# A small fp32 product between Z's two batches, and one stretch for x's transposes, bias rows and first S

### What does this kernel compute?

```python
h = jnp.maximum(_layernorm(x, axis=-1), 0.0)          # (16, 512, 128)
x0 = h
h = jnp.einsum('bnd,ed->bne', x0, fc_in_w) + fc_in_b
alph = sigmoid(alpha_train)[:, None]
w_eff = w * clip(d, 0.0, 1.0) @ w.T
for _ in range(8):                                     # dt = 1/8
    ax = jnp.einsum('nm,bmd->bnd', adj, h)
    f = alph * 0.5 * (ax - h) + h @ w_eff - h + x0
    h = h + dt * f
return x + h
```

### What does the change do?

The first S, the bias rows and both batches of x's transposes stand in one stretch behind the square, and `fr(1)` stands between Z's batches. The bias rows use the other ps_tp bank and are copied by VectorE instead of ScalarE. Step 0 uses its four banks in another order and waits for L2T's low parts one by one. VectorE adds the second R product into C, and three more powers of R, after Z's first low part. ScalarE makes the third L2T high part ahead of the second first-S high part, and Z's high part ahead of x's. GpSimd waits for 18 instead of 21 operations on C.

```diff
@@ -40,7 +40,7 @@
 WARM_UP = 25
 FILL_R = (5, 5, 1)
 
-FR_READ = (11, 21)
+FR_READ = (11, 18)
 C_COMPLETE = 24
 ODD = (5, 3, 1)
 E_MOST = 1e20
@@ -145,11 +145,11 @@
         ps_acc = banks("ps_acc", T)
         ps_st = banks("ps_st", 2)
         ps_tp = banks("ps_tp", 2)
-        ps_step = [[ps_acc[2], ps_acc[3], ps_st[0], ps_st[1]], [ps_tp[0], ps_tp[1], ps_acc[0], ps_acc[1]]]
+        ps_step = [[ps_st[1], ps_acc[2], ps_acc[3], ps_st[0]], [ps_tp[0], ps_tp[1], ps_acc[0], ps_acc[1]]]
         ps_fr = [ps_tp[0], ps_tp[1]]
         ps_x0T = [ps_st[0], ps_st[1]]
         ps_q = ps_step[1]
-        ps_b = ps_tp[0]
+        ps_b = ps_tp[1]
         ps_z = [ps_st[0], ps_acc[0]]
 
 
@@ -348,11 +348,6 @@
 
                 act.wait_ge(S_set, T * s + t + 1)
                 nc.scalar.activation(S_hi[(s + 1) % 2][:, t], S[:, t], ACT.Copy).then_inc(S_hi_set, 1)
-
-            def b_rows_whole():
-
-                act.wait_ge(b_rowsT_done, 1)
-                nc.scalar.activation(b_rowsT[:], ps_b[0:GIANT, 0:2 * P], ACT.Copy).then_inc(b_rowsT_set, 1)
 
             column_to_rows()
             act.wait_ge(R_done, 3)
@@ -381,17 +376,16 @@
             ins.then_inc(normed1_set, 1)
             x0_high(0)
             x0T_whole(0)
-            b_rows_whole()
             x0T_whole(1)
             x0_high(1)
             l2_high(0)
             first_s_high(0)
             l2_high(1)
+            l2_high(2)
             first_s_high(1)
-            l2_high(2)
             l2_high(3)
+            z_high(0)
             x0T_high(0)
-            z_high(0)
             x0T_high(1)
             z_high(1)
             act.wait_ge(G_set, 16)
@@ -432,7 +426,7 @@
             def fr(n):
 
                 if n:
-                    pe.wait_ge(R_set, 4)
+                    pe.wait_ge(S4_set, NB)
                 else:
                     pe.wait_ge(fc_in, 16)
                 nc.tensor.matmul(ps_fr[n][:], fc_sb, R[:, 1 + 4 * n:5 + 4 * n, :], start=True, stop=True).then_inc(FR_done, 1)
@@ -491,9 +485,10 @@
 
                 pe.wait_ge(fcT_in, 16)
                 pe.wait_ge(x0T_set, b + 1)
-                pe.wait_ge(C_chain, FR_READ[b])
-                if b == 0:
+                if b:
                     pe.wait_ge(b_rowsT_set, 1)
+                else:
+                    pe.wait_ge(C_chain, FR_READ[0])
                 for t in range(T):
                     ins = nc.tensor.matmul(ps_tp[b][:, t * D:(t + 1) * D], x0T[:, b, t * P:(t + 1) * P], fcT, start=True, stop=True)
                 ins.then_inc(S4_done, 1)
@@ -501,7 +496,7 @@
             def b_power_rows():
 
                 pe.wait_ge(b_scaled_set, 1)
-                pe.wait_ge(C_chain, FR_READ[0])
+                pe.wait_ge(R_set, 4)
                 nc.tensor.matmul(ps_b[0:GIANT, 0:P], b_scaled[:, 0, :], ident[:], start=True, stop=True)
                 nc.tensor.matmul(ps_b[0:GIANT, P:2 * P], b_scaled[:, 1, :], R[:, GIANT, :], start=True,
                                  stop=True).then_inc(b_rowsT_done, 1)
@@ -535,15 +530,17 @@
                 def split(m):
                     if s:
                         pe.wait_ge(S_lo_set, T * (s - 1) + m + 1)
-                    elif m == 0:
+                    else:
                         pe.wait_ge(S4_lo_set, NB)
-                        pe.wait_ge(L2T_lo_set, T)
+                        pe.wait_ge(L2T_lo_set, m + 1)
 
                 def bank_free(n):
-                    if s == 0 and n == 2:
+                    if s == 0 and n == 0:
+                        pe.wait_ge(x0T_set, NB)
+                    elif s == 0 and n < T - 1:
+                        pe.wait_ge(L2T_lo_set, n + 2)
+                    elif s == 0:
                         pe.wait_ge(Z_lo_set, 1)
-                    elif s == 0 and n == 3:
-                        pe.wait_ge(x0T_set, NB)
                     elif s == 1:
                         pe.wait_ge(q_set, T + n + 1)
                     elif s >= 2:
@@ -583,12 +580,12 @@
             for m in range(T):
                 l2_last(m)
             transpose_x0(0)
-            fr(1)
+            transpose_x0(1)
             b_power_rows()
-            transpose_x0(1)
             first_s(0)
             first_s(1)
             make_z(0)
+            fr(1)
             make_z(1)
             step(0)
             pe.wait_ge(C_lo_set, 1)
@@ -705,6 +702,11 @@
                 dve.wait_ge(S_hi_set, T * s + t + 1)
                 n = (s + 1) % 2
                 lo_part(S_lo[n][:, t], S[:, t], S_hi[n][:, t]).then_inc(S_lo_set, 1)
+
+            def b_rows_whole():
+
+                dve.wait_ge(b_rowsT_done, 1)
+                nc.vector.tensor_scalar(b_rowsT[:], ps_b[0:GIANT, 0:2 * P], 1.0, None, ALU.mult).then_inc(b_rowsT_set, 1)
 
             def r_terms(k, *powers):
 
@@ -802,9 +804,9 @@
             dve.wait_ge(rstd_set, 1)
             normalize(0)
             b_times_r(1, GIANT)
-            add_c(in_turn(r_terms(0, 3, 4), r_terms(2, 3, 4), r_terms(4, 3)) + r_terms(0, 5))
-            add_fr(1)
             x0_low(0)
+            b_rows_whole()
+            add_c(in_turn(r_terms(0, 3), r_terms(2, 3), r_terms(4, 3)))
             first_s(0)
             x0_low(1)
             first_s(1)
@@ -815,7 +817,8 @@
             l2_low(2)
             l2_low(3)
             z_low(0)
-            add_c(r_terms(2, 5) + r_terms(0, 6, 7))
+            add_fr(1)
+            add_c(in_turn(r_terms(0, 4, 5, 6, 7), r_terms(2, 4, 5)))
             assert added[0] == C_COMPLETE
             x0T_low(0)
             dve.wait_ge(C_hi_set, 1)
```

### What did one profiled run look like?

How to read it: one execution, slowest core, us unless ns; L and a number is a source line. 1 busy time by engine, 2 the same in 40 slices (tenths; PEclk the granted TensorE clock), 3 DMA queues, 4 the chain that set the end, 5 groups by cost and what they waited for, 6 DMA issues and landing times.

```text
span 66.0 us, 1141 instructions; the slowest of 8 cores (65.2 to 66.0 us)
## 1 busy us (share of the span) xinstructions
PE 62.3 (94%) x392; PEld 54.0 (82%) x392; DVE 47.3 (72%) x130; ACT 29.2 (44%) x62; POOL 23.1 (35%) x60
## 2 busy tenths in 40 slices
PE   5999999999999999999999999999999999999910
PEld 5987568888884798889998888888999999999900
DVE  0267499999897969999499839988574932960730
ACT  5590799085673489967980001212022610620000
POOL 4460063291008888888700003647150000000000
PEclk9999999999999999999999999999999999999999
DMA  0697999400000006200000000000000000000242
GB/s 0 196 93 238 315 275 328 145 0 0 10 5 0 5 5 231 84 0 0 5 0 10 0 0 0 0 0 0 0 0 0 0 0 10 0 0 0 73 166 79
DMA packets 2754, 3.75 MB, mean 57 GB/s; under 512 B 308, under 2 KB 1852, under 8 KB 2748
## 3 DMA queue, kind: packets, MB, share of 16 engines
q1 hardware_dynamic: 2748, 3.68, 18.8%
HBM read 3.15 MB, written 0.53 MB: 56 GB/s over the span
## 4 chain that ended last, share of the span: by engine, by line
PE 94%; DVE 1%; issue 0%
PE ps_acc L418 10%; PE ps_acc L420 10%; PE ps_acc L419 10%; PE ps_acc L424 6%; PE ps_tp L418 6%; PE ps_tp L420 6%; PE ps_tp L419 6%; PE ps_acc L454 6%; PE ps_st L418 4%; PE ps_st L420 4%; PE ps_acc L459 4%; PE ps_st L419 4%; PE ps_acc L462 4%; PE ps_tp L429 4%; PE ps_tp L498 3%; PE ps_tp L438 3%
## 5 line engine op out<-in xcount | busy, mean ns | idle before, releaser
L350 ACT ACTIVATE S_hi<-S 128x256 fp32r<-128x256 f32 x12 | 5.0, 418 | 19.1 <-DVE S L702 19.1
L419 PE MATMUL ps_acc<-S_lo,L2T_hi 128*128 128x256 f32 x32 | 8.8, 276 | 0.0
L420 PE MATMUL ps_acc<-S_hi,L2T_lo 128*128 128x256 f32 x32 | 8.8, 276 | 0.0
L418 PE MATMUL ps_acc<-S_hi,L2T_hi 128*128 128x256 f32 x32 | 8.8, 276 | 0.0
L609 DVE TENSOR_TENSOR S_lo<-S,S_hi 128x256 fp32r<-128x256 f32 (+1 forms) x14 | 6.7, 477 | 0.4
L419 PEld LDWEIGHTS ps_acc<-S_lo,L2T_hi 128*128 128x128 f32 x32 | 6.0, 188 | 0.0
L418 PEld LDWEIGHTS ps_acc<-S_hi,L2T_hi 128*128 128x128 f32 x32 | 6.0, 188 | 0.0
L420 PEld LDWEIGHTS ps_acc<-S_hi,L2T_lo 128*128 128x128 f32 x32 | 6.0, 188 | 0.0
L287 POOL TENSOR_SCALAR gated_q<-q,gate 128x256 f32<-128x256 f32 x4 | 1.9, 478 | 11.0 <-DVE q L692 11.0
L424 PE MATMUL ps_acc<-const-bfloat16-1.0 128*128 128x128 bf16 x36 | 4.5, 308 | 0.8 <-PEq L878 0.8
L250 POOL TENSOR_TENSOR odd<-odd,odd_term 128x128 f32<-128x128 f32 x9 | 4.8, 528 | 0.8
(11 more groups left out here) (157 smaller groups left out, 175.7 us busy)
## 6 DMA issues: line engine op xcount, KB each, us to landing
N_sb<-inputs SPq DMA_DIRECT2D x4, 192.0 KB, 5.8
NT_sb<-inputs SPq DMA_DIRECT2D x3, 256.0 KB, 6.0
xs<-inputs SPq DMA_DIRECT2D x2, 256.0 KB, 6.4
G<-b_kept SPq DMA_DIRECT2D x1, 512.0 KB, 3.9
out<-y SPq DMA_DIRECT2D x4, 128.0 KB, 2.0
N_sb<-inputs SPq DMA_DIRECT2D x1, 256.0 KB, 2.7
mats<-inputs SPq DMA_DIRECT2D x2, 64.0 KB, 5.6
cols<-inputs SPq DMA_DIRECT2D x1, 67.0 KB, 2.1
```

Of the source, the lines that this page charges most:

```text
L350: nc.scalar.activation(S_hi[(s + 1) % 2][:, t], S[:, t], ACT.Copy).then_inc(S_hi_set, 1)
L418: nc.tensor.matmul(o, a[0], b[0], start=start, stop=False)
L419: nc.tensor.matmul(o, a[0], b[1], start=False, stop=False)
L420: return nc.tensor.matmul(o, a[1], b[0], start=False, stop=stop)
```

### How long did it take before?

| | |
|---|---|
| time, median of 3 (lowest, highest) | 68.4 us (68.21, 68.55) |
| the profiled execution's own time | 67.86 us |
| its span, slowest core (all cores) | 66.0 us (65.2 to 66.0) |
| granted TensorE clock | 1.0 on seven cores, 0.994 on core 7 |
| busy: TensorE, VectorE, ScalarE, GpSimd | 94%, 72%, 44%, 35% |
| TensorE's share of the chain that ended last | 94% |
| first of the q products starts | 35.54 us |

### What did the forecast say?

TensorE was taken to set the time, with 94% of the chain that ended last; no TensorE work goes away, only gaps. 68.4 - 0.35 = 68.05 us, range 67.7 to 68.4.

### What happened to the run time?

New time over old: 0.990, so faster.

The kernel takes 67.53 us (median of 6, 67.43 to 67.76) against 68.32 us before (median of 6, 67.71 to 68.55): ratio 0.990, 95% interval 0.986 to 0.994. Repeated beside other kernels it took 67.35 us (median of 4) against 68.18, ratio 0.989 (0.986 to 0.992).

The account below looks back on a forecast made before the run.

Parts of the forecast that it names:

- The side: Whole kernel: predicted to end faster than before, chance 0.52, against 0.41 for within half a per cent and 0.07 for slower.
- I count 0.35 us of the 0.46 as gained: TensorE's small products: excess of batch 1's transposes, first bias-row product and first S is 0.46 us, 0.35 of it gained.
- the excess of the transposes: x's transposes on TensorE: batch 1, behind the bias rows, took 0.58 us against 0.44 for batch 0, 0.14 too much.
- its 0.09 us: First bias-row product on TensorE: took 0.31 us against 0.22 for the second, 0.09 too much.
- the start-up cost of this product: Small 4-column bias-row product: still has some start-up cost, so only 0.35 of the 0.46 us counts as gained.
- The wait named for the first S: First S waits for ScalarE's bias-row copy, ended at 22.45: 1.99 us for 16 passes against 1.76, 0.23 too much.
- The slower side: VectorE holds up the step's or C's low parts about 0.5 us more than is gained: 68.6 us; slower, chance 0.07.
- C itself came in time: q products want C about 0.4 us sooner; VectorE has three microseconds in hand, moved C terms add about 0.6 us.

### Why was the prediction wrong?

The forecast was 68.05 us with a range of 67.7 to 68.4, from 0.35 us gained in gaps between TensorE's small products. The side was right, but by luck: the reason given for it gives back about 0.1 us on some cores and costs up to 0.5 us on others. The size was not right (67.53 and 67.35 us in two measurements).

**The main cause, which the forecast left out.** Before, step 0's first product waited for all four low parts of L2T, and the last of them ended only 0.2 to 0.4 us ahead of it. On some cores TensorE then ran steps 0 to 3 at 117.8 instead of 113.6 ns a pass, at an unchanged granted clock of 1.0: 0.82 us over 192 passes. I call such cores slow-paced. Two of the sixteen profiled cores of the kernel before did; that it is so in most executions is read from the spans alone. One such core of eight is enough, as the slowest sets the time. Two parts of the change remove this, and each does so alone: the low part now ends 1.3 us ahead, and step 0 waits for the low parts one by one. With the second fc-R product moved alone, one wait for all low parts but a lead of more than 1 us, none of eight cores was slow-paced. Step 0's banks and waits alone took the kernel from 68.18 to 67.57 us (ratio 0.993) with no stage shortened; the kernel after with its last low part 0.1 to 0.3 us ahead of step 0 and one wait for all took 68.25 us and had slow-paced cores again, though it keeps the new order of banks, so that the order is not what helps. Executions with a core of 66.2 us or more: 34 of 46 before, none of 10 after, 8 of 10 with the low part late.

**"I count 0.35 us of the 0.46 as gained": this step failed.** It counted the excess time of three small pieces: batch 1's transposes, the first bias-row product and the first S. The stretch from x's first transpose to step 0 went from 9.88 to 9.80 us. Only the excess of the transposes went (0.15 us). The first bias-row product, 4 columns wide, took 0.31 us also behind transposes, so its 0.09 us belongs to the product and not to the order. The forecast left 0.11 us of the 0.46 for the start-up cost of this product; 0.31 us stayed, 0.09 in it and 0.22 in the first S behind it.

**The wait named for the first S was real, and removing it gained nothing.** The excess was put down to ScalarE's copy of the bias rows. In all forty profiled cores in which ScalarE makes this copy, the first S's first weight load starts 0.11 to 0.12 us after the copy ends, also where the second fc-R product stands between the two. So the load did wait. With the copy moved to VectorE and waited for only by batch 1 it does not, and the first S still took 1.98 instead of 1.99 us. Pass by pass, the last fifteen take 0.112 us each in both kernels and the first takes 0.31. In the new order the first S stands behind the 4-column bias rows, and what stands there is about 0.15 to 0.2 us longer in every order tried: the transposes 0.58 us instead of 0.44, the second fc-R product 1.07 instead of 0.86. The change took this cost from the transposes and gave it to the first S. What makes it is open.

**Missed: Z's passes became a little slower**, from 2.75 and 2.73 to 2.78 and 2.77 us for twelve. For the first batch this is scatter between cores: core 7 had 2.77 us before, core 4 has 2.74 after. The second batch's 0.04 us is there on every core whenever the second fc-R product stands between the batches; it takes back a part of the 0.15 us, and why is open.

**Missed: a new wait.** The forecast asked only whether VectorE would be late behind the stretch. The bias rows come 0.42 us sooner after the square and need sums that end with VectorE's layer norm, by way of GpSimd. On four of eight profiled cores this cost 0.15 to 0.56 us, and in the second profile 0.1 us on one. With the second fc-R product moved alone it struck five of eight (stretches of 10.09 to 10.39 us), and the kernel gained nothing measurable (ratio 0.999, 0.995 to 1.002) though no profiled core was slow-paced.

**The slower side** was to come from VectorE holding up the low parts. They are earlier, not later: the additions into C that stood in front of them now stand behind. C itself came in time, as forecast: on core 0 VectorE began its first low part 2.55 us ahead of the first q product, against 2.86 before. The price of this side was also added up wrong: 0.5 us more than is gained, on 68.4 us, makes 68.9, not 68.6.

**What the chosen profile could and could not show.** The profiled execution of before took 67.86 us, below the median of 68.4, and none of its cores was slow-paced. What it did show is the small lead. On its slowest core:

```profile
28.16 1.40 DVE L615 SCALAR_TENSOR_TENSOR L2T_lo<-ps_acc,gate,L2T_hi 128x512 fp32r<-128x512 f32 x2
29.94 0.28 PE L418 MATMUL ps_acc<-S_hi,L2T_hi 128*128 128x256 f32 x1
```

The last low part ended at 29.56 and step 0 began at 29.94. I read a wait that ends before the engine is free as costing nothing.

What stays open: why some cores fall into the slow pace and others with the same lead do not. In the traces in which step 0 waits once for all low parts, 5 of the 23 cores with a lead under 0.35 us were slow-paced, none of the 9 with 0.35 to 0.41 us, and none of the 8 with over 1 us. Whether the rest of the gain beyond the 0.7% of banks and waits is the 0.1 us of the stretch and something else is not settled either: the intervals (0.989 to 0.997 and 0.986 to 0.992) overlap.

### What carries over to other kernels?

A wait that is met a few tenths of a microsecond before its engine needs it need not be free when a long train of equal products follows. Here a full microsecond of lead removed the cost, and so did splitting the wait so that the first product waits only for what it reads. On eight cores look at the spans of all cores in several executions before trusting one profile: a median core that stands still beside a slowest core that moves points to something that strikes single cores. When a small product is moved up, follow its inputs back through the other engines on the core where they come last, and ask which product will then stand behind it: the gap there may move along instead of going away.

### What did the hardware show that I had not expected?

TensorE has two steady paces for the same 256-column products with a weight load each: 113.6 and 117.8 ns from start to start, granted clock 1.0 and engine busy throughout in both, and a core that enters step 0 in the slow one is still in it in steps 1 to 3, although the 512-column q products, 11.15 and 11.16 us, lie between. The Trainium skill's page "TensorE: Matmul & The Clock Gate", section "Back-to-back issue gap", gives N / 2.4 + 2.5 ns for one isolated product; for 256 columns that is an estimate of 109 ns. Both paces in these traces lie above it, and the measurements decide.

The slow pace is tied to how shortly before the train a wait is met: with the wait split it was absent in 24 profiled cores, six of them with leads under 0.35 us, and with the single wait and leads of 0.10 to 0.31 us it came back on two of eight. What goes on inside TensorE none of these runs shows.

A 4-column fp32 product costs 0.31 us when it stands first, 0.22 when second, and what follows it pays too: the first pass of the first S behind it takes 0.31 us and the other fifteen 0.112 each, while eight transposes behind the square take 0.87 us, 0.109 each.
